# Turning a kernel's input to feature-major form with VectorE's 32x32 transposes instead of TensorE's transposes

### What does this kernel compute?

```python
h = x                                            # layer 0: gated graph unit, in_mat = out_mat = adj
for _ in range(3):
    a = einsum('nm,bmd->bnd', adj, h); av = concat([a, a], -1)
    z = sigmoid(lin(av, w3) + lin(h, u3))
    r = sigmoid(lin(av, w4) + lin(h, u3))
    hv = tanh(lin(av, w5) + lin(r * h, u5))
    h = (1 - z) * h + z * hv
x = layernorm(x + h)
q, k, v = x @ Wq.T, x @ Wk.T, x @ Wv.T           # layer 1: relation without softmax
rel = adj.T * einsum('bnd,bmd->bnm', q, k)
x = layernorm(x + (rel / norm(rel, axis=2)) @ v)
x = layernorm(x + (adj @ x) @ w2 + b2)           # layer 2
x = layernorm(x + norm_adj @ (x @ w3s) + b3)     # layer 3
return x
```

### Which lines change?

From the second pair on, the feature-major form no longer comes from TensorE. Four further DMAs per pair read x again from memory in runs of 32 elements (128 bytes), so that each 32x32 block lies in the partitions where its transpose belongs. Two VectorE instructions per pair transpose all the blocks in place, straight into the full feature-major state. ScalarE then makes one copy for each half instead of two. The first pair is still turned by TensorE (`turn_first`, `first_hi`). The fixed orders of all engines in `body` and `finish` are new; the start of `body` is shown for three engines, and the rest of the reordering is of the same kind (steps that stay the same in another order).

```diff
+    x_turnable = x.rearrange("b n d -> (b n) d").rearrange("(t r k) (c q i) -> t q k c r i", r=T // 32, k=32, q=4,
+                                                            i=32)
+        x_blocks = sb("x_blocks", [P, C, T])
             def load_front(p):
-                sp.wait_ge(s_in_turned, upto(p - 1))
+                if not later(p - 1):
+                    sp.wait_ge(s_in_turned, upto(0))
                 sp.wait_ge(state_f.s_node_lo, upto(2 * p - 2))
                 sp.dma_start(x_front[:], x_pairs[p]).then_inc(s_x_front, 16)
+            def load_blocks(p):
+                if later(p - 1):
+                    sp.wait_ge(state_f.s_feat, upto(2 * p - 2))
+                for b in range(4):
+                    sp.dma_start(x_blocks[32 * b:32 * b + 32].rearrange("k c (r i) -> k c r i", i=32),
+                                 x_turnable[p, b]).then_inc(s_x_blocks, 16)
             load_front(1)
+            load_blocks(1)
...
             with sp.Fori(1, LAST) as p:
                 load_front(p + 1)
+                load_blocks(p + 1)
                 load_back(p)
                 store(main, p - 1)
...
             # TensorE
-            def turn_input(p, k):
-                pe.wait_ge(s_x_front, 16 * p + 16)
-                if later(p):
-                    pe.wait_ge(front.s_z, upto(2 * p - 1, k))
+            def turn_first(k):
+                pe.wait_ge(s_x_front, 16)
                 for g in range(G):
                     for c in range(C):
                         last = pe.transpose(front.ps0[:, k, g * N + c * P:g * N + (c + 1) * P],
...
-            def base(L, n, k):
+            def base(L, n, k, pair=None):
                 S = L.state
+                if pair is not None:
+                    pe.wait_ge(front.s_z, upto(n - 1, k))
                 pe.wait_ge(S.s_feat_lo, upto(n))
...
             def body(p, q):
                 for k in range(2):
-                    turn_input(p, k)
-                for k in range(2):
                     mix(back, q, k)
                 for k in range(2):
                     base(back, q, k)
                 reset(back, q, 0)
+                candidate_mixed(back, q, 1)
+                update(back, q, 0)
                 mix(front, 2 * p, 0, p)
                 reset(back, q, 1)
-                update(back, q, 0)
+                mix(front, 2 * p, 1, p)
+                update(back, q, 1)
                 candidate_mixed(back, q, 0)
-                mix(front, 2 * p, 1, p)
-                candidate_mixed(back, q, 1)
-                base(front, 2 * p, 0)
-                candidate_reset(back, q, 0)
-                update(back, q, 1)
-                candidate_reset(back, q, 1)
+                for k in range(2):
+                    candidate_reset(back, q, k)
+                for k in range(2):
+                    base(front, 2 * p, k, p)
...
             # ScalarE
-            def input_hi(p, k):
-                if later(p):
-                    act.wait_ge(front.s_base, upto(2 * p - 1))
-                    act.wait_ge(front.s_kept, upto(2 * p - 1))
-                    act.wait_ge(front.s_rh, upto(2 * p - 1))
-                act.wait_ge(s_in_turned, upto(p, k))
+            def first_hi(k):
+                act.wait_ge(s_in_turned, upto(0, k))
                 copy(state_f.feat_hi[:, k], front.ps0[:, k]).then_inc(state_f.s_feat_hi, 1)
                 copy(state_f.feat[:, k], front.ps0[:, k]).then_inc(state_f.s_feat, 1)
+            def input_hi(p, k):
+                act.wait_ge(front.s_base, upto(2 * p - 1))
+                feat_hi(state_f, 2 * p, k)
...
             # VectorE
+            def turn_blocks(p, k):
+                dve.wait_ge(s_x_blocks, 64 * p)
+                dve.transpose(state_f.feat[:, k], x_blocks[:, k]).then_inc(state_f.s_feat, 1)
             def input_lo(p, k):
-                dve.wait_ge(state_f.s_feat, upto(2 * p, k))
-                dve.tensor_tensor(state_f.feat_lo[:, k], state_f.feat[:, k], full(state_f.feat_hi[:, k]),
-                                  ALU.subtract).then_inc(state_f.s_feat_lo, 1)
+                feat_lo(state_f, 2 * p, k)
...
             def body(p, q):
                 for k in range(2):
                     a_lo(back, q, k)
-                for k in range(2):
-                    input_nodes_lo(p, k)
+                turn_blocks(p, 0)
+                input_nodes_lo(p, 0)
                 reset_h(back, q, 0)
-                a_lo(front, 2 * p, 0)
+                input_nodes_lo(p, 1)
                 rh_lo(back, q, 0)
-                keep(back, q, 0)
                 input_lo(p, 0)
                 reset_h(back, q, 1)
+                rh_lo(back, q, 1)
+                turn_blocks(p, 1)
                 input_lo(p, 1)
-                rh_lo(back, q, 1)
+                a_lo(front, 2 * p, 0)
+                keep(back, q, 0)
                 candidate_part(back, q, 0)
```

More of the change, by code:

```diff
@@ L369, in finish @@
                 inverse_std(last_pair, 0, 2, 1)
+                inverse_std(last_pair, 0, 3, 0)
                 for k in range(2):
                     inverse_std(main, LAST - 1, 3, k)
-                for k in range(2):
-                    inverse_std(last_pair, 0, 3, k)
+                inverse_std(last_pair, 0, 3, 1)
             for i, b in enumerate((l2_b, l3_b)):
@@ L585, in body @@
-                update(back, q, 1)
-                candidate_reset(back, q, 1)
+                for k in range(2):
+                    candidate_reset(back, q, k)
+                for k in range(2):
+                    base(front, 2 * p, k, p)
                 reset(front, 2 * p, 0)
[L588 to L591, removed]
+                turn_h3(main, q, 0)
                 reset(front, 2 * p, 1)
@@ L593, in body @@
                 candidate_mixed(front, 2 * p, 0)
-                update(front, 2 * p, 1)
+                turn_h3(main, q, 1)
+                candidate_mixed(front, 2 * p, 1)
                 turn_x1(main, q, 0)
-                candidate_mixed(front, 2 * p, 1)
+                for k in range(2):
+                    update(front, 2 * p, k)
+                candidate_reset(front, 2 * p, 0)
+                values(main, q, 0)
+                keys(main, q, 0)
                 turn_x1(main, q, 1)
-                keys(main, q, 0)
@@ L608, in body @@
                 sum_squares(main, q, 0)
                 attend(main, q, 0)
-                mix(front, 2 * p + 1, 0)
+                for k in range(2):
+                    mix(front, 2 * p + 1, k)
+                base(front, 2 * p + 1, 0)
                 sum_squares(main, q, 1)
-                mix(front, 2 * p + 1, 1)
                 attend(main, q, 1)
[L614 to L617, removed]
@@ L618, in body @@
-                for k in range(2):
-                    mix_nodes(main, q, 0, k)
+                reset(front, 2 * p + 1, 0)
+                base(front, 2 * p + 1, 1)
+                reset(front, 2 * p + 1, 1)
+                mix_nodes(main, q, 0, 0)
                 update(front, 2 * p + 1, 0)
-                for k in range(2):
-                    convolve(main, q, 0, k)
+                mix_nodes(main, q, 0, 1)
+                convolve(main, q, 0, 0)
+                update(front, 2 * p + 1, 1)
@@ L645, in finish @@
                 for k in range(2):
-                    base(front, 2 * LAST, k)
-                reset(front, 2 * LAST, 0)
+                    base(front, 2 * LAST, k, LAST)
+                for k in range(2):
+                    reset(front, 2 * LAST, k)
+                candidate_mixed(front, 2 * LAST, 0)
+                update(front, 2 * LAST, 0)
                 candidate_mixed(front, 2 * LAST, 1)
-                reset(front, 2 * LAST, 1)
-                update(front, 2 * LAST, 0)
-                candidate_mixed(front, 2 * LAST, 0)
                 update(front, 2 * LAST, 1)
@@ L654, in finish @@
                     candidate_reset(front, 2 * LAST, k)
-                reset(back, LAST - 1, 0)
-                candidate_mixed(back, LAST - 1, 0)
+                for k in range(2):
+                    reset(back, LAST - 1, k)
                 for k in range(2):
@@ L659, in finish @@
                 update(back, LAST - 1, 0)
-                reset(back, LAST - 1, 1)
+                base(front, 2 * LAST + 1, 0)
                 for k in range(2):
                     mix(front, 2 * LAST + 1, k)
-                for k in range(2):
-                    base(front, 2 * LAST + 1, k)
+                candidate_mixed(back, LAST - 1, 1)
+                base(front, 2 * LAST + 1, 1)
                 for k in range(2):
                     reset(front, 2 * LAST + 1, k)
-                candidate_mixed(front, 2 * LAST + 1, 1)
                 candidate_mixed(front, 2 * LAST + 1, 0)
@@ L682, in finish @@
                 for k in range(2):
+                    base(front, 2 * LAST + 2, k)
+                reset(front, 2 * LAST + 2, 0)
+                for k in range(2):
                     turn_h3(main, LAST - 1, k)
```

(125 more changed lines are left out.)

359 lines of the change are left out of this document (170 added, 189 removed).

### What does the profiler show before the change?

One profiled execution on the slowest core, in us unless ns is written; L12 is line 12 of the kernel. 1 busy time (PEld: TensorE's weight loads), 2 busy tenths in 40 slices (PEclk: granted clock), 3 DMA queues, 4 the chain that ended last, 5 costly groups with the idle time before them and its releaser, 6 DMA issues.

```text
span 1301.9 us, 21283 instructions
## 1 busy us (share of the span) xinstructions
PE 1277.1 (98%) x7912; PEld 1138.8 (87%) x7912; DVE 1004.4 (77%) x2202; ACT 593.6 (46%) x1005; POOL 159.1 (12%) x302
## 2 busy tenths in 40 slices
PE   7899999999999999999999999999999999999996
PEld 6789899898998989889898998989889898998896
DVE  4668788686877868788686886868778687884798
ACT  4444444444444445444444444444444444543442
POOL 1001011010110111111010110101101111110022
PEclk9899999999999999999999999999999999999999
DMA  5010100000010010000100000000000100000000
GB/s 178 1 33 1 33 17 17 32 0 32 16 32 16 0 48 0 32 16 0 48 0 32 16 26 22 0 32 16 32 16 0 48 0 32 16 4 13 1 1 33
DMA packets 29384, 29.17 MB, mean 22 GB/s; under 512 B 2352, under 2 KB 28464, under 8 KB 29360
## 3 DMA queue, kind: packets, MB, share of 16 engines
q1 hardware_dynamic: 27808, 28.32, 6.5%
q0 software_dynamic: 192, 0.52, 0.2%
q10 hardware_dynamic: 1360, 0.01, 0.1%
HBM read 20.45 MB, written 8.39 MB: 22 GB/s over the span
## 4 chain that ended last, share of the span: by engine, by line
PE 95%; DVE 3%; DMA 1%; issue 0%; POOL 0%; ACT 0%; ACTq 0%; DVEq 0%
PE b_ps L395 45%; PE f_ps L395 43%; PE f_ps L490 2%; PE f_ps L436 1%; PE b_ps L507 1%; PE b_ps L490 1%; DMA bias_in<-in_L_gnn_u_b 1%; PE b_ps L537 1%; DVE hf_feat L1200 0%; DVE f_stats L1184 0%; DVE b_stats L1184 0%; DVE f_cand L1141 0%; DVE normed L1200 0%; ACTq L804 0%; DVE f_a_lo L1119 0%
## 5 line engine op out<-in xcount | busy, mean ns | idle before, releaser
L331 POOL TENSOR_TENSOR b_var_eps<-b_moments,eps 128x2 f32<-128x2 f32 x120 | 41.1, 343 | 809.1 <-DVE b_moments L1191 809.1
L801 ACT ACTIVATE b_a_hi<-b_ps 128x512 fp32r<-128x512 f32 x60 | 36.1, 602 | 107.6 <-PE b_ps L395 61.0
L333 POOL TENSOR_TENSOR b_rstd<-b_var_eps,neg_half 128x2 f32<-128x2 f32 x120 | 83.8, 699 | 9.4
L801 ACT ACTIVATE b_a_hi<-normed 128x512 fp32r<-128x512 f32 x60 | 37.8, 630 | 100.0 <-DVE normed L1200 100.0
L801 ACT ACTIVATE f_a_hi<-f_ps 128x512 fp32r<-128x512 f32 x68 | 40.6, 598 | 89.5 <-PE f_ps L395 88.2
L395 PE MATMUL f_ps<-adjT_hi,hf_node_hi 128*128 128x256 f32 x264 | 75.6, 286 | 0.0
L834 ACT ACTIVATE f_gate<-f_ps,bias_r 128x512 f32<-128x512 f32 x66 | 45.5, 689 | 64.4 <-PE f_ps L395 64.2
L395 PE MATMUL f_ps<-adjT_hi,hf_node_lo 128*128 128x256 f32 x264 | 74.5, 282 | 0.0
L395 PE MATMUL f_ps<-adjT_lo,hf_node_hi 128*128 128x256 f32 x264 | 74.5, 282 | 0.0
L801 ACT ACTIVATE b_rh_hi<-b_ps 128x512 fp32r<-128x512 f32 x90 | 53.5, 594 | 41.5 <-PE b_ps L395 41.5
L1228 DVE TENSOR_TENSOR b_rh_lo<-b_ps,b_rh_hi 128x512 fp32r<-128x512 f32 x90 | 61.8, 688 | 8.5 <-ACT b_rh_hi L801 6.3
(11 more groups left out here) (318 smaller groups left out, 4658.9 us busy)
## 6 DMA issues: line engine op xcount, KB each, us to landing
x_front<-in_x SPq DMA_DIRECT2D x16, 512.0 KB, 3.5
x_back<-in_x SPq DMA_DIRECT2D x15, 512.0 KB, 3.4
out<-result SPq DMA_DIRECT2D x15, 512.0 KB, 3.0
x_back<-in_L_gnn_u_w SPq DMA_DIRECT2D x2, 256.0 KB, 9.3
bias_out<-in_L_gnn_bias POOLq DMA_DIRECT2D x4, 128.0 KB, 6.6
b_z<-in_L_gnn_w_w SPq DMA_DIRECT2D x1, 512.0 KB, 11.1
b_gate<-in_L_gnn_w_w SPq DMA_DIRECT2D x1, 512.0 KB, 12.1
b_kept<-in_L_gnn_w_w SPq DMA_DIRECT2D x1, 512.0 KB, 12.9
```

Of the source, the lines that this page charges most:

```text
L333: pool.tensor_tensor(Y.rstd[:, g], Y.var_eps[:, g], neg_half[:], ALU.pow).then_inc(Y.s_rstd, 1)
L801: return act.activation(dst, src, ACT.Copy)
```

### What were the times without the change?

| | before |
|---|---|
| time, median of 3 runs | 1302.68 us (1302.36 to 1303.87) |
| time of the profiled execution / its span | 1303.88 us / 1301.9 us |
| TensorE busy | 1277.1 us, 98% |
| TensorE weight load busy | 1138.8 us, 87% |
| VectorE busy | 1004.4 us, 77% |
| ScalarE busy | 593.6 us, 46% |
| GpSimd busy | 159.1 us, 12% |
| granted TensorE clock, mean | 0.996 |
| chain of work that ended last | TensorE 95%, VectorE 3%, DMA 1% |

### What did the forecast say?

The prediction took TensorE to bound the kernel: 1302.7 us, less 13.2 for fifteen batches of transposes, plus 2 of new waits, gave 1291.5 us; it predicted 1291 us, range 1286 to 1298.

### Did it help?

Run time stayed within half a per cent, down by 0.34%.

| | before | after |
|---|---|---|
| time, median of 7 runs | 1303.02 us (1302.36 to 1303.87) | 1298.88 us (1297.83 to 1299.75) |
| ratio of after to before | | 0.9966, 95% interval 0.9954 to 0.9977 |
| profiled execution: time / span | 1303.88 / 1301.9 us | 1298.17 / 1296.2 us |

The kernel became faster by 0.34%, 4.1 us in the medians and 5.7 us between the two profiled executions, of which one was slower than its median and the other faster. The prediction had said 1291 us and a range of 1286 to 1298.

A forecast was written before the change was run, and what follows sets the result against it.

The forecast's parts named there:

- a batch of eight transposes is worth 0.88 us: On TensorE: eight transposes take 0.79 us plus 0.09 in the matmul behind them; fifteen batches make 13.2 us.
- inside the loop whatever TensorE no longer does is saved: In the loop: TensorE is busy 80 of 80 us, so removed work is saved unless a new wait opens.
- the term for what comes back: At the turn of the loop: without the transposes as filler, TensorE waits 0 to 0.3 us per pair, some 2 us in all.
- strongest way to the other side: Every turn waits over 1.2 us for VectorE's late splits, 18 us in all, time 1307 us; chance of slower 0.05.
- Where the wait would stand: At the turn of the loop: at the back lane's mix, right behind the convolutions, 0 to 0.3 us per pair.
- VectorE has room for the two new transposes: In the loop: at 0.7 to 1.4 us each, VectorE's load in 80 us rises from 63 to about 66 us.
- the block load is off the path: DMAs: 4,096 more packets per pair need at most 12.5 us on 16 engines, of a pair's roughly 75 us.
- The end of the kernel: In the last 62 us latencies rule, and the new order may give or take 2 us.

### Why the prediction missed its range

**Main cause.** The change took eight TensorE transposes from each of 15 pairs, 13.2 us of TensorE's time, but the span became only 5.7 us shorter, because TensorE then waited for low parts that VectorE delivered late. In the order of steps that was built, TensorE stands still once per turn, for 0.39 us, at the second graph's product with the adjacency matrix in layer 3. With one step of VectorE, the fill of that graph (it puts input and bias into the PSUM bank on which the products add up), put back behind the split that TensorE waits for, this wait was gone and the kernel took 1295.63 us, 0.9946 (0.9929 to 0.9962) of before against 0.9966 (0.9954 to 0.9977) for the whole change.

With the new input put in and the old order kept, the kernel took 1302.39 us, 0.9995 (0.9985 to 1.0004) of before: from the second turn on 0.30 of 0.87 us per turn were gained, 3.8 us, and 2.9 us of that were lost again before the loop, in its first turn and at the end. The new order of all engines brought the gain to 0.49 us per turn and made the end 1.8 us shorter.

**That TensorE bounds the loop and a batch of eight transposes is worth 0.88 us** was right as a price. With that fill put back and cut to 8 of 256 columns, so that TensorE had no late step in a turn, a turn took 78.03 us against 78.89 before, 0.86 less.

**That inside the loop whatever TensorE no longer does is saved** was the reading that misled. It rested on the busy times of an 80 us stretch, TensorE 80.00 and VectorE 63.06. VectorE's 17 idle microseconds lie mostly elsewhere in the turn. In the some 10 us from the last normalisation ahead of layer 3's second split to the statistics behind the products with layer 3's weights, its timeline lists only 0.58 and 0.30 us of idle time before and 0.58 and 0.16 us after, and an average over the turn does not show it. The 80.00 did not show slack or its absence either: the kernel after still shows 79.88 with a wait of 0.39 us in every turn, as records of matmuls overlap.

**The step that failed is the term for what comes back**, put at 0 to 0.3 us per pair and 2 us in all. In the two traces 7.5 us came back: 0.38 us in each of 14 turns, 5.4 us; 1.3 us more in the first turn (0.87 of transposes that lay in a wait of 1.51 us, 0.4 of a low clock that lasted longer into real work); 0.7 us before the first turn; 0.1 us at the end. By the median times it was 9.1 us; the difference is the spread between executions. The prediction named waits for VectorE's late splits as its strongest way to the other side, at over 1.2 us per turn. The kind of wait was right and both sizes, the one in the sum and the one in the rival, were off.

Where the wait would stand was put wrong too: behind the products with layer 3's weights, at the back lane's mix (its product of adjacency matrix and state). That held with the old order (the mix 0.36 us late, the first product with the gates' weights behind it 0.22). In the order that was built it stood earlier, in layer 3, with the fill and the new state ahead of the split. With the fill alone put back a turn took 78.22 us instead of 78.40. Moving one more VectorE step changed nothing (1295.89 us, 78.22 us): the wait only went to the next product. The remaining 0.2 us per turn went when the fill's work was cut by 0.5 us, so VectorE's load has a part in them.

**What the prediction left out is GpSimd.** In the kernel after, its two operations ahead of the late split took 0.55 and 1.02 us where they had taken 0.19 and 0.69, and VectorE idled 0.58 us for them, which it had not done before. TensorE's wait is shorter than that. So the slower GpSimd may be as much a cause of the wait as the place of the fill; that is an estimate from the traces, and no run took it away. It stands in the kernels with the fill put back too.

**That VectorE has room for the two new transposes** was right. They took 705 ns each, and made to handle 32 of 512 columns they took 204 ns and a turn stayed at 78.40 us. They stand where VectorE has idle time: the idle stretch behind the first one grew from 1.89 to 2.39 us when they were made small. The Trainium skill, in "VectorE: DVE Perf Modes", section "The three transpose paths", says that VectorE transposes only within 32x32 blocks and not across them; that is why the load has to place the blocks. No run here tried a transpose across blocks. The Trainium skill, in "Vector Engine (DVE) Microarchitecture Reference", section "3.8 The reshape front-end and per-opcode configuration", says that the transpose sustains one element per cycle and lane. By the clock of 0.96 GHz that the Trainium skill states in "VectorE: DVE Perf Modes", section "Specifications", that is an estimate of 533 ns for 512 columns without fixed cost. The trace agrees in kind: (705 - 204) / 480 columns is 1.04 ns per column.

**That the block load is off the path** was right: in the trace of the kernel after no wait of TensorE or VectorE inside the loop ends with it.

**The end of the kernel**, where the prediction allowed 2 us either way, gave 0.75 us from the last mark on, nearly the 0.87 of its one batch. That was partly luck: with the old order the end was 1.0 us longer than before, and the new order happened to win 1.8 us back.

**Left open.** The first mark came 0.67 us later than before, and in all kernels with the new input it came at 58.3 to 58.95 us against 57.92 in the one trace of before. The first block load was issued only at 15.08 us, when TensorE was already 0.8 us behind (15.03 against 14.20 us at the same transposes), so it cannot be its cause; whether the delay is more than the spread of the first loads' landing was not tried. Nor were the orders of the other engines changed one by one, or the new order run with the transposes kept.

### What carries over to other kernels?

Before work is taken off the engine that bounds a kernel, ask what the other engines do while it runs: read their timeline in that very stretch, not their share of a turn. Work on the full engine that covers a stretch in which its supplier delivers late is worth only part of its time (0.30 of 0.87 us per turn here) until the supplier's steps there are put in the order in which they are needed, or some of them are moved out. Follow such a late step back through the engine that the supplier waited for, too: here that was GpSimd. And measure a turn from start to start of a fixed instruction, as a busy share near 100% does not tell a wait of 0.4 us in each turn.

### What was not expected of the hardware?

If the packets of before kept their price, the added DMA packets of 128 bytes were much cheaper than the bound of 49 ns that those larger packets (1018 bytes on average) gave: (0.106 x 16 x 1296.2 - 0.065 x 16 x 1301.9) / (90208 - 27808) is about 14 ns each. By bytes that is a little under half the rate of the packets before, and far from a limit here.

VectorE's transpose of 128x512 float32 elements costs what its other float32 operations of that size cost (705 against about 690 ns):

```profile
L1184 DVE STREAM_TRANSPOSE hf_feat<-x_blocks x30: 676/705/709, 67.9 to 1166.8; 128x512 f32<-128x512 f32 x30
```

Splitting a batch of eight TensorE transposes in two costs next to nothing: four take 0.36 us and the matmul behind them is 0.08 longer, 0.88 us for two batches against 0.87 for one of eight. The kernel after has the same number of batches per turn as before although one of them is gone, and with VectorE's wait taken away a turn still comes out at 78.03 us.

GpSimd's small operations became slower in the new order without a change of their own: its busy time went from 159.1 to 182.9 us for the same 302 instructions, and was 158.1 us with the new input in the old order. The traces show beside which VectorE instructions this happens. In the 14 turns of the kernel after, each of the 70 adds (`b_var_eps`) that began while VectorE worked on an instruction with two full operands in SBUF, such as `f_kept<-f_z,hf_feat` or `b_ps<-normed,bias_out`, took 0.55 us. Each of the other 42, beside which VectorE read its data from PSUM, as in `v_lo<-b_ps,v_hi`, took 0.20 us. The powers (`b_rstd`) took 1.02 us when they began during a fill or a `b_a_lo`, and 0.69 us otherwise. No run varied this alone.
